# First attention's values moved in the loop, the routers' choice ahead of the first unit, latent attention by sequences

## The edit

Three parts. In `stage_attn0`, `vt` becomes a tensor of the whole stage; SP issues 6 of the 24 moves of values in the preparation, POOL 6 others, both after two groups of values, and SP the other 12 in the loop block; ACT evicts the first two groups after 12 of its 16 query copies. In `normed_experts`, DVE runs `scores` and `picks` ahead of the first unit's product and `top2` behind it, and ACT runs `odds` ahead of its first unit. In `latent_attention` queries are stored by sequence (`l_q`: sequence, column block, position), the latents by sequence on two halves of the rows, and the loop runs 8 units of four sequences: 24 score matmuls of 111 stationary and 37 moving columns (three groups of three heads' queries in a row, the last only partly used), one exponential on ACT with the maximum subtracted and the sum taken by DVE, and per sequence three transposes, one copy and four mix matmuls (two halves of the rows by two quarters of the columns), with a project per tile of three sequences.

```diff
+        def move_values(eng, lo, hi, parts, landed):
+
+            for q in range(G):
+                for a in parts:
+                    for x, y in ((0, 32), (32, S)):
+                        eng.dma_start(vx[a * S + x:a * S + y, lo:hi, q, :, :].rearrange("j t p x -> j t (p x)"),
+                                      vt[q * S + x:q * S + y, lo:hi, a, :, :, :].rearrange("j t p b x -> j t (p b x)")
+                                      ).then_inc(landed, 16)
...
-                for m, (lo, hi) in enumerate(((0, 4), (4, NT))):
-                    sp.wait_ge(n["values"], 2 if m == 0 else 6)
-                    for q in range(G):
-                        for a in range(2):
-                            for x, y in ((0, 32), (32, S)):
-                                sp.dma_start(
-                                    vx[a * S + x:a * S + y, lo:hi, q, :, :].rearrange("j t p x -> j t (p x)"),
-                                    vt[q * S + x:q * S + y, lo:hi, a, :, :, :].rearrange("j t p b x -> j t (p b x)")
-                                ).then_inc(s[f"v_in{m}"], 16)
+                sp.wait_ge(n["values"], 2)
+                move_values(sp, 0, 4, (0,), s["v_in0"])
...
+                pool.wait_ge(n["values"], 2)
+                move_values(pool, 0, 4, (1,), s["v_in1"])
...
+                act.wait_ge(n["zero_q"], 1)
+                for c in range(KC):
+                    act.wait_ge(n["qu"], NCH * (c + 1))
+                    for p in range(4):
+                        if c == 1 and p == 2:
+                            act.wait_ge(n["zero_v"], 1)
+                            values(0)
+                            values(1)
+                        for q in range(2):
+                            dst, src = moved(c, p, q)
+                            nc.scalar.activation(dst, src, ACT.Copy)
+                for m in range(2, 6):
+                    values(m)
...
+                move_values(sp, 4, NT, (0, 1), s["v_in2"])
...
-                        pe.wait_ge(s["v_in0"], 192)
+                        pe.wait_ge(s["v_in0"], 96)
+                        pe.wait_ge(s["v_in1"], 96)
                     if i == 4 and c == 0:
-                        pe.wait_ge(s["v_in1"], 192)
+                        pe.wait_ge(s["v_in2"], 192)
...
-                if j == (LAG if gated else 0):
+                if j == 0:
...
-                    if i == 0 and S0 and j < 2:
-                        (picks, top2)[j]()
-                    if i == 0 and S0 and j == 3:
-                        dve.wait_ge(n["gates"], 1)
...
             if gated:
+                scores()
+                picks()
                 unit(0, 0, 0, None)
-                scores()
+                top2()
                 unit(0, 0, 1, None)
-                if not S0:
-                    picks()
-                    top2()
-                    dve.wait_ge(n["gates"], 1)
+                dve.wait_ge(n["gates"], 1)
...
-        q = sb("l_q", [P, C, TV])
+        q = sb("l_q", [P, B * C * S + S])
         kx = sb("l_kx", [P, TV])
-        lat = sb("l_latb", [TT, NT, LAT])
+        lat = sb("l_latb", [HD + S, B, LAT])
         wvo = sb("l_wvo", [P, GG, D])
-        neg = sb("l_negb", [TT, TT])
+        neg = sb("l_negb", [TT, S])
...
-                        for t in range(NT):
-                            R = min(TT, TV - t * TT)
-                            last = nc.tensor.transpose(pm[0:R, 0, t * LAT:(t + 1) * LAT], kx[0:LAT, t * TT:t * TT + R],
-                                                       ident[0:LAT, 0:LAT])
+                        for b in range(B):
+                            last = nc.tensor.transpose(pm[0:S, b // 16, b % 16 * LAT:(b % 16 + 1) * LAT],
+                                                       kx[0:LAT, b * S:(b + 1) * S], ident[0:LAT, 0:LAT])
...
+                        for a in range(0, 2 * HD, HD):
+                            last = nc.scalar.activation(lat[a:a + S, :, :].rearrange("p (g b) x -> p g (b x)", g=2),
+                                                        pm[0:S, :, :], ACT.Copy)
...
-                    return kx[:, :] if j == 0 else q[:, j - 1, :]
+                    if j == 0:
+                        return by_seq(kx[:, :])
+                    return q[:, 0:B * C * S].rearrange("p (b c j) -> p c b j", c=C, j=S)[:, j - 1, :, :]
...
+                    for i in range(4):
+                        b = 4 * u + i
+                        for g in range(NG):
+                            for a in range(2):
+                                at, lo = slice(a * HD, (a + 1) * HD), b * C * S + g * TT
+                                last = nc.tensor.matmul(
+                                    psS[0:TT, u % 2 * 2 + a, (i * NG + g) * S:(i * NG + g + 1) * S], q[at, lo:lo + TT],
+                                    kx[at, b * S:(b + 1) * S], start=True, stop=True)
+                    last.then_inc(s["s_mm"], 1)
...
+                def turn(b):
+
+                    u, i = divmod(b, 4)
+                    pe.wait_ge(s["norm"], u + 1)
+                    if b >= 2:
+                        pe.wait_ge(s["pT"], b - 1)
+                    for g in range(NG):
+                        src = e[:, u % 2, i * NG + g, :, :].rearrange("p a j -> p (a j)")[:, 0:HD + S]
+                        last = nc.tensor.transpose(psT[0:HD + S, b % 2, g * TT:(g + 1) * TT], src, ident[0:TT, 0:TT])
+                    last.then_inc(s["turned"], 1)
...
+                def mix(b):
+
+                    t, i = divmod(b, G)
+                    pe.wait_ge(s["pT"], b + 1)
+                    if i == 0 and t:
+                        pe.wait_ge(s["oT"], t)
...
+                            at = (2 * a + e4) * LAT
+                            last = nc.tensor.matmul(
+                                psM[at:at + LAT, i * GG * S:(i + 1) * GG * S], lat[a * HD:a * HD + S, b, :],
+                                pT[a * HD:a * HD + S, b % 2, e4 * GG * S:(e4 + 1) * GG * S], start=True, stop=True)
...
+                scores(0)
+                scores(1)
+                turn(0)
+                turn(1)
+                for b in range(B):
+                    if b % 4 == 0 and b // 4 + 2 < U:
+                        scores(b // 4 + 2)
+                    mix(b)
+                    if b + 2 < B:
+                        turn(b + 2)
+                    if b % G == G - 1 and b >= 2 * G - 1:
+                        project(b // G - 1)
+                for t in range((B - 1) // G - 1, NT):
+                    project(t)
...
+                exps(0)
+                weights(0)
+                weights(1)
+                exps(1)
+                for b in range(B):
+                    if b + 2 < B:
+                        weights(b + 2)
+                    if b % 4 == 2 and b // 4 + 2 < U:
+                        exps(b // 4 + 2)
+                    if b % G == G - 1 or b == B - 1:
+                        mixed(b // G)
...
+                softmax(0)
+                normed(0)
+                softmax(1)
+                normed(1)
+                for b in range(B):
+                    if b % 4 == 0 and b // 4 + 2 < U:
+                        softmax(b // 4 + 2)
+                    if b % G == G - 1 and b >= 2 * G - 1:
+                        add(b // G - 1)
+                    if b % 4 == 3 and b // 4 + 2 < U:
+                        normed(b // 4 + 2)
+                for t in range((B - 1) // G - 1, NT):
+                    add(t)
```

More of the change, by code:

```diff
@@ L600, in _, with values @@
                                              bias=uv[:, 0, c:c + 1]).then_inc(n["qu"], 1)
[L601 to L609 removed]
+                def values(m):
                     act.wait_ge(n["mm"], 18 + m + 1)
@@ L3998, in exps @@
-                    last.then_inc(s["exp"], 1)
-                def weights(u):
-                    R = rows(u)
-                    if u >= 2:
-                        act.wait_ge(s["mix"], u - 1)
-                    for a in range(2):
-                        act.wait_ge(s["turned"], 2 * u + a + 1)
-                        nc.scalar.activation(pT[0:R, u % 2, a, :, 0:R],
-                                             psT[0:R, a, 0:4 * R].rearrange("p (j t) -> p j t", t=R), ACT.Copy
-                                             ).then_inc(s["pT"], 1)
@@ L4011, in mixed @@
[L4011 to L4025 removed]
+                    if u == 0:
+                        act.wait_ge(s["zero"], 1)
```

185 lines of the change are left out of this document (67 added, 118 removed).

## What the kernel has to compute

```python
term1 = jnp.einsum('bhqd,bhkd->bhqk', Q, K)          # 16 heads of 16
scores = (term1 + term3 + _rel_shift(term2 + term4)) / jnp.sqrt(jnp.asarray(dk, dtype=x.dtype))
attn = jax.nn.softmax(scores, axis=-1)
out = jnp.einsum('bhqk,bhkd->bqhd', attn, V).reshape(B, S, H * dv)
return out @ Wo + bo
```

```python
probs = jax.nn.softmax(x @ W_router, axis=-1)
topv, topi = jax.lax.top_k(probs, TOPK)              # 2 of 8
topv = topv / jnp.sum(topv, -1, keepdims=True)
```

```python
q = (x @ Wq).reshape(b, t, H, D).transpose(0, 2, 1, 3)
kv = (kv_latent @ Wkvb).reshape(b, t, H, NOPE).transpose(0, 2, 1, 3)
q = jnp.concatenate([q_nope, _rope(q_rope)], axis=-1)
k = jnp.concatenate([kv, _rope(k_rope)], axis=-1)
v = jnp.concatenate([kv, jnp.zeros_like(k_rope)], axis=-1)
att = jnp.einsum('bhqd,bhkd->bhqk', q, k) / jnp.sqrt(jnp.float32(D))
att = jnp.where(mask, att, jnp.float32(-jnp.inf))    # causal
y = jnp.einsum('bhqk,bhkd->bhqd', jax.nn.softmax(att, axis=-1), v)
return y.transpose(0, 2, 1, 3).reshape(b, t, H * D) @ Wo
```

## Where the time went without the edit

| | us |
|---|---|
| three runs | 2040.03, 2044.94, 2045.87 |
| median | 2044.94 |
| profiled execution | 2042.88 |
| its span in the profile | 2041.0 |
| mean granted clock of TensorE, as a share | 0.843 |

### Profiler output for the unedited kernel

The page is one execution under the profiler, slowest core; times in us unless marked ns, Lnnn a source line. Parts: engine busy times, 40 slices in busy tenths (PEclk is TensorE's granted clock), DMA queues, the critical chain, the costliest instruction groups (busy, mean ns, idle before and its releaser), DMA issues. The chain is left out here.

```text
span 2041.0 us, 23929 instructions
## 1 busy us (share of the span) xinstructions
PE 1440.9 (71%) x8142; PEld 1134.0 (56%) x8142; DVE 1460.6 (72%) x2433; ACT 866.2 (42%) x1905; POOL 602.6 (30%) x395
## 2 busy tenths in 40 slices
PE   3678222469997825787657970797768889778797
PEld 3466101359997412344346970795347779556687
DVE  7566777898665459999945753687976466789576
ACT  5456230355552344554412530673233243369532
POOL 1400002122220028999805305125212141100310
PEclk9888555779999868898967995799889979889799
DMA  3410100111100003422045612101343010310110
GB/s 94 102 29 2 42 0 0 50 48 42 42 1 29 0 3 141 131 63 69 0 151 128 186 58 49 27 19 36 103 124 83 19 39 16 81 25 1 40 32 25
DMA packets 65583, 108.80 MB, mean 53 GB/s; under 512 B 34684, under 2 KB 43927, under 8 KB 63850
## 3 DMA queue, kind: packets, MB, share of 16 engines
q1 hardware_dynamic: 57725, 93.44, 15.7%
q0 software_dynamic: 6176, 8.84, 2.2%
q10 hardware_dynamic: 1562, 5.00, 0.8%
HBM read 83.85 MB, written 18.13 MB: 50 GB/s over the span
## 5 line engine op out<-in xcount | busy, mean ns | idle before, releaser
L2478 PE MATMUL c_pc<-c_st,ident 128*128 128x407 f32 x384 | 157.0, 559 | 49.4 <-POOL c_st L2441 42.2
L2433 POOL TENSOR_TENSOR c_dbub<-c_dub,c_bcb 128x814 f32<-128x814 f32 x96 | 169.5, 1788 | 16.4 <-DMA c_bcb<-s_bc 9.4
L2417 ACT ACTIVATE c_da<-s_delta,s_a 128x407 f32<-128x407 f32 x192 | 108.1, 594 | 115.1 <-DVE c_st L2525 100.2
L2478 PEld LDWEIGHTS c_pc<-c_st,ident 128*128 128x128 f32 x384 | 77.2, 208 | 127.7 <-POOL c_st L2441 59.0
L2521 DVE TENSOR_TENSOR_SCAN c_da<-c_da,c_dbub 128x814 f32<-128x814 f32 x60 | 110.6, 1843 | 1.7 <-POOL c_dbub L2433 1.7
L2019 ACT ACTIVATE e_sg<-e_pu,e_b 128x444 f32<-128x444 f32 (+1 forms) x96 | 56.6, 590 | 80.1 <-PE e_pu L1945 74.5
L2100 DVE TENSOR_TENSOR e_sg<-e_sg,e_gate 128x444 f32<-128x444 f32 (+1 forms) x96 | 54.7, 570 | 47.9 <-ACT e_sg L2019 44.7
L3172 DVE SCALAR_TENSOR_TENSOR dc_acc<-dc_pp,dc_cw,dc_acc 128x1311 f32<-128x1311 f32 x48 | 75.9, 1584 | 17.1 <-ACT dc_acc L3105 15.2
L1907 POOL TENSOR_TENSOR e_wlb<-e_wb,e_whb 128x1024 fp32r<-128x1024 f32 x16 | 42.1, 2657 | 125.8 <-ACT e_whb L1994 125.8
L2707 POOL DMA_INDIRECT me_xe<-m_xs,mt_rowsb x48 | 48.2, 1003 | 77.4 <-DVE mt_rowsb L2873 36.7
L2441 POOL TENSOR_TENSOR c_st<-c_st,c_bcb 128x814 f32<-128x814 f32 x36 | 68.6, 1906 | 4.6 <-DVE c_st L2518 4.6
(11 more groups left out here) (679 smaller groups left out, 4718.6 us busy)
## 6 DMA issues: line engine op xcount, KB each, us to landing
c_bcb<-s_bc SPq DMA_DIRECT2D x48, 407.0 KB, 4.1
m_wb<-in_m_w SPq DMA_DIRECT2D x16, 768.0 KB, 7.4
e_wb<-in_e_w SPq DMA_DIRECT2D x4, 2048.0 KB, 7.9
m_ys<-me_yb SPq DMA_DIRECT2D x16, 384.0 KB
d_z<-d_first ACTq DMA_DIRECT2D x11, 384.0 KB, 2.7
d_first<-d_z SPq DMA_DIRECT2D x11, 384.0 KB, 3.4
le_wb<-in_l_w_e SPq DMA_DIRECT2D x9, 384.0 KB, 3.0
de_wb<-in_d_w_e SPq DMA_DIRECT2D x8, 384.0 KB, 3.1
```

The lines of the kernel that those rows point to most:

```text
L2417: last = nc.scalar.activation(da[k % 2][:, c * CH:(c + 1) * CH], delta[:, t, c0 + c, :], ACT.Exp, scale=a[:, n, c0 + c:c0 + c + 1])
L2433: nc.gpsimd.tensor_tensor(wide(dbu[k % DB][:, :]), du[:, t, c0:c0 + HC, :], bc[n][:, 0:1, :].broadcast_to([P, HC, CH]), ALU.mult).then_inc ...
L2478: last = nc.tensor.matmul(pc[:, c, 0:CH], ident[:, :], st[k % YB][:, c * CH:(c + 1) * CH], start=False, stop=(n == N - 1), skip_group_chec ...
```

## Timing with the edit

New time over old: 0.9842, so faster.

The changed kernel takes 2010.80 us (median of four runs, 2008.10 to 2013.63) beside 2043.31 us before; the ratio is 0.9842, with a 95% interval of 0.9821 to 0.9863. Timed once more it gave 0.9840 (0.9812 to 0.9868). The forecast was 2008 us.

A forecast was written before the change was run, and what follows sets the result against it. No single engine was taken to set the end: late engines in three stretches did, with ACT binding the latent loop. 2042.88 - 14.2 - 8.0 - 12.8 = 2007.9, so 2008 us; range 1994 to 2031.

The forecast's parts named there:

- 14.2 + 8.0 + 12.8: Gains forecast in us: first attention's start 14.2, both expert stages 8.0, latent attention with its preparation 12.8.
- nothing but its own six issues and the barrier: First attention's start: all that was said to queue behind POOL's new wait; six issues at 1.2 us, 7.2 us.
- nothing is credited: First attention's loop: TensorE's shorter idling might spare its clock a fall, but 0 us was counted for it.
- The second rival: First attention: POOL's issues slowed to 3.1 us each by DVE's copies, loop start 108.1, total 2014 to 2019; chance 0.08.
- The loss that it charged: Expert stages: new waits from a late first product and POOL's weight splitting, 1.7 us a stage, 3.4 in all.
- the bound of 3.4: Expert stages: most that each may lose anew, 1.5 us from a late first product and 1.84 from POOL.
- The period is TensorE's: Latent loop: PE becomes the bound at 8.6 us a unit, above DVE's 5.8 and its chain with ACT, 7.6.
- the price of the scores: Latent loop: narrow moving operands don't help, so 48 passes at today's 0.06 us each, 2.9 us a unit.
- short waits and slow clock: Latent loop: 3.4 us allowed on top of PE's work, within the forecast loop of 85.9 us.
- The third rival, the clock: Latent loop: short pieces leave PE at 1.2 GHz, costing up to 57 us more, total 2065 us; chance 0.04.
- the 13.6 us: Latent loop: forecast gain, 85.9 us against the 99.5 us read from the profile before.
- The first rival, the mix in series: Latent loop: mix passes follow one another, 1.11 us instead of 0.42, 22 us more, total 2030 us; chance 0.12.

The follow-up runs named there:

- top2_later: The changed kernel with top2 behind the second unit's product instead of between the first and second; ratio 0.9835 to the kernel before.
- values: The kernel before with only the first attention's moves of values changed (some issued in the loop, some by POOL); ratio 0.9939, 2038.66 us.
- choice: The kernel before with only the router's choice put ahead of the experts' first unit; ratio 0.9988 to the kernel before.
- warm_gap: The changed kernel with 22 useless matmuls on TensorE behind the latent preparation's last product, ahead of the barrier; ratio 0.9923 to the kernel before.

## Afterwards

### Why the prediction was right, step by step

The total is right (2008 for 2010.8) partly by luck. Each part gave less than forecast: the touched stages gave 26.6 us by the traces, where the sum had 14.2 + 8.0 + 12.8 = 35.0. Some 2.4 of the 26.6 are the clock at the end of before's latent loop, 2.6 us more lie in stages that nobody touched, and the medians differ by 32.5; where the other 3 us lie, no trace shows.

**Part 1: the start is right, the reason half so, and the clock was missed.** The start was put at 96.7 and is 96.17; the preparation is 14.3 us shorter (14.2). But POOL's issue costs 3.82/6 = 0.64 us, not 1.2, so its issues end at 92.06 and not at 95.7. In their place POOL's moves hold the barrier until they have landed, to 95.7, which no step had: "nothing but its own six issues and the barrier" left the landing out, and that the start agrees is luck. The other step that failed is "nothing is credited" for the clock: it was weighed as a possible gain, and it became a loss of 4.5 us inside the loop, since the clock, which before was back at 1.00 some six us after the loop's start, fell a second time, to 0.50 from 107 on (0.65 over 110 to 125). Of the eight traces with this start, two don't have that loss. The second rival, POOL's issues at 3.1 us by the Trainium skill ("SBUF — State Buffer", "A bandwidth-pool intuition that's wrong (but worth ruling out)"), did not come: six take 3.82 us beside DVE's work. DVE's float32 copies, of which the page speaks, start only at 91.21, so they overlap the last of POOL's issues alone, and the case hardly tests the page.

**Part 2: nearly right in size, its loss too small.** 8.0 us were forecast and about 6.8 found, once stretches with the same router are compared: 4.8 and 2.0, where the working had 5.5 and 2.5. The loss that it charged, 1.7 us a stage, is too small: the changed kernel has two waits a stage, 1.02 + 1.71 and 1.41 + 1.70 us, so 2.7 and 3.1, near the bound of 3.4. The second stands behind top2, as **top2_later** shows. POOL's weight split lengthens DVE's small operations, as charged: two of top2's take 2.06 us beside it in the changed kernel's delta experts, and 0.41 in top2_later, where they no longer run beside it. In the latent experts the new waits are as long as the old ones (2.63 us and two short ones of 0.32 and 0.19), so what was gained there is the clock in the 21 matmuls behind the wait, 1.56 us by the working; in the delta experts it is about half of the gain (2.41).

**Part 3: the mechanism is right, one term is too small.** The period is TensorE's, as forecast. Scores 2.47 us to the next start (2.9 were counted; 1.03/16 unrounded is 0.064, which makes 3.1), mix 0.38 (0.42), turn 0.46 or less (0.35), project 1.89 a tile (1.92): at most 8.4 us for four sequences instead of 8.6. The reading behind the price of the scores was a slow one: the router's 0.19 us a pass was taken at a granted clock of 0.50 and is 5.30/44 = 0.12 where the router is fast; passes of 37 columns cost 0.051, a little less than the 0.064 of 111. The fourth mix comes 24.0 us after the start (23.7), held by ACT's order as counted. The loop ends at 1881.19, 89.0 us after its start, for 85.9. The mis-sized term is the 3.4 us for "short waits and slow clock": behind the fourth mix the clock stays at 1.2 GHz for 11 us more (to 1827.2), which costs about half of that, 5.5 (an estimate; TensorE is busy throughout), and the later waits are 0.97, 0.88 and 0.60, together 8.0. The third rival, the clock, was thus at work, at a tenth of its price. The preparation cost 0.5 us (0.8), which its scatter between executions hides; DVE's strided writes cost nothing, 1.39 us each as before. The base of the 13.6 us, 99.5, was itself long by the clock at the loop's end: the same loop took 96.97 and 97.29 us in values and choice.

The first rival, the mix in series, is refuted by the steady unit's rows: eight passes in 0.38 us, where eight of 148 columns in a row would take 8 x 148/256 x 1.89/8 = 1.09 us. Even the two row halves alone one after the other, each half's two column quarters side by side, would take half of that, 0.55. The Trainium skill ("TensorEngine Tiling (Array Packing)", "Gotcha 1: PSUM Pressure") would forbid two row halves in one bank at the same time; no such serial order is to be seen in this loop's times.

### What to carry to other kernels

Before crediting a stage with a gain or a loss, compare the same untouched matmuls in both traces: the 44 router matmuls took 5.3 or 8.25 us with the same code, as much as the edits were worth. When idle time of TensorE is cut but not ended, ask at which clock the work behind it will run; in the first attention a wait of 3.5 to 4.1 us was followed by a loop of over 93 us in six of eight traces, one of 0.9 us in none of three. And ask what else a barrier waits for: transfers that POOL issued ahead of it held it until they had landed, nearly 3 us after every engine had done its work, where SP's let it go 0.98 us after the last issue.

### What the runs showed that was not expected

TensorE's clock fell while the engine was busy with passes of 37 columns (1.00 to 0.50 between 1799 and 1800 in **warm_gap**). In the changed kernel's first attention it fell at 107, two us after a wait of 1.74 us, and stayed down over some 13 us without a wait (0.65 in 110 to 125). Four matmuls of two passes each, of 37 rows by 32 columns on two row halves and four column quarters of the array, all into one PSUM bank, took 0.38 us together.
